# A Mamba and sparse-expert block on 8 cores: three products by C of the selective scan made by VectorE instead of GpSimd

**Profiler page.** The page is one execution under the profiler, slowest core; times in us unless marked ns, Lnnn a source line. Parts: engine busy times, 40 slices in busy tenths (PEclk is TensorE's granted clock), DMA queues, the critical chain, the costliest instruction groups (busy, mean ns, idle before and its releaser), DMA issues.

```text
span 340.4 us, 4446 instructions; the slowest of 8 cores (333.2 to 340.4 us)
## 1 busy us (share of the span) xinstructions
PE 293.6 (86%) x1505; PEld 238.8 (70%) x1505; DVE 266.9 (78%) x325; ACT 219.1 (64%) x497; POOL 278.9 (82%) x179
## 2 busy tenths in 40 slices
PE   7899399969794979999597987959999799899895
PEld 7776268757672778887476875848888678767674
DVE  1488897988899898799887857799989688334663
ACT  4477669887297943689698608985487307634570
POOL 4890798999999997899999999999999957610163
PEclk9999879989799785999989998987999999999999
DMA  7965929211303203020302312030312000000100
GB/s 188 286 204 75 275 91 165 90 65 62 125 2 122 93 32 127 0 108 18 123 22 102 124 66 90 33 121 5 123 36 77 0 2 0 2 0 2 46 3 31
DMA packets 10097, 26.69 MB, mean 78 GB/s; under 512 B 1173, under 2 KB 3608, under 8 KB 9882
## 3 DMA queue, kind: packets, MB, share of 16 engines
q1 hardware_dynamic: 10070, 26.40, 25.6%
q10 hardware_dynamic: 4, 0.00, 0.0%
HBM read 25.74 MB, written 0.66 MB: 78 GB/s over the span
## 4 chain that ended last, share of the span: by engine, by line
POOL 37%; PE 23%; DVE 14%; issue 12%; ACT 10%; DMA 3%; DVEq 0%; POOLq 0%; ACTq 0%
POOL h L588 23%; POOL h L600 10%; PE y_ps L1149 5%; DVE h L1474 4%; DVE decay_ps L1474 4%; PE decay_ps L1247 3%; ACT decay_ps L844 3%; DMA bc_all<-bc_scratch 2%; PE work_ps L1163 2%; PE work_ps L1280 2%; POOL u L569 2%; PE work_ps L1080 2%; PE decay_ps L1297 1%; PE decay_ps L1080 1%; PE decay_ps L1236 1%
## 5 line engine op out<-in xcount | busy, mean ns | idle before, releaser
L588 POOL TENSOR_TENSOR h<-u,bc_all 128x1024 f32<-128x1024 f32 x63 | 148.7, 2386 | 15.0 <-DVE h L1687 10.4
L1149 PE MATMUL y_ps<-h,ident 128*128 128x256 f32 x512 | 130.0, 406 | 5.7 <-POOL h L600 5.7
L1149 PEld LDWEIGHTS y_ps<-h,ident 128*128 128x128 f32 x512 | 102.3, 204 | 24.1 <-POOL h L600 8.3
L844 ACT ACTIVATE decay_ps<-dt,neg_a 128x255 f32<-128x255 f32 x256 | 105.9, 460 | 6.6 <-DVE h L1474 6.4
L1474 DVE TENSOR_TENSOR_SCAN h<-decay_ps,h 128x1024 f32<-128x1024 f32 x32 | 73.1, 2283 | 13.2 <-POOL h L588 7.4
L1474 DVE TENSOR_TENSOR_SCAN decay_ps<-decay_ps,h 128x1024 f32<-128x1024 f32 x32 | 73.2, 2287 | 8.2 <-ACT decay_ps L844 8.0
L600 POOL TENSOR_TENSOR h<-h,bc_all 128x1024 f32<-128x1024 f32 x32 | 75.8, 2370 | 0.5 <-DVE h L1474 0.5
L1487 DVE TENSOR_TENSOR h<-decay_ps,bc_all 128x1024 f32<-128x1024 f32 x32 | 39.2, 1224 | 2.2
L1080 PE MATMUL work_ps<-h_t,in_w_sb 128*128 128x256 f32 x112 | 29.1, 412 | 3.6 <-ACT z L787 2.7
L632 POOL TENSOR_TENSOR h<-first_picked,h 128x512 bf16<-128x512 f32 x8 | 10.6, 1348 | 25.4 <-ACT h L894 25.4
L1080 PEld LDWEIGHTS work_ps<-h_t,in_w_sb 128*128 128x128 f32 x112 | 23.3, 211 | 8.3 <-ACT z L787 3.1
(11 more groups left out here) (185 smaller groups left out, 365.9 us busy)
## 6 DMA issues: line engine op xcount, KB each, us to landing
bc_all<-bc_scratch SPq DMA_DIRECT2D x32, 512.0 KB, 3.8
in_w_sb<-in_w_dram SPq DMA_DIRECT2D x4, 512.0 KB, 12.1
h<-wmod_dram SPq DMA_DIRECT2D x1, 1024.0 KB, 14.5
out_w_sb<-out_w_dram SPq DMA_DIRECT2D x1, 1024.0 KB
xproj_sb<-xproj_dram SPq DMA_DIRECT2D x1, 640.0 KB, 11.5
x_buf<-x_dram SPq DMA_DIRECT2D x2, 256.0 KB, 7.3
h<-wmod_dram SPq DMA_DIRECT2D x1, 512.0 KB, 5.9
dt_w_sb<-dt_w_dram SPq DMA_DIRECT2D x1, 512.0 KB, 12.8
```

Of the source, the lines that this page charges most:

```text
L588: pool.tensor_tensor(states(s), u[d][:, j:j + 1, :].broadcast_to([P, SQ, T]), b_all[:, q % 2], ALU.mult).then_inc(w_done, 1)
L844: last = act.activation(decay_ps[:, k % 2, i, lo:hi], dt[d][:, j, lo:hi], ACT.Exp, scale=neg_a[:, d, j, SQ * q + i:SQ * q + i + 1])
L1149: last = pe.matmul(y_ps[:, j, :], ident[:], states(s)[:, i, :], start=False, stop=(q == NQ - 1 and i == SQ - 1), skip_group_check=True)
```

**Timings so far.**

- time, median of 3 runs: 341.19 us (340.07 to 342.33)
- profiled execution: time, span of its slowest core: 342.21 us, 340.4 us
- spans of the 8 cores: 333.2 to 340.4 us
- TensorE busy: 293.6 us (86%)
- GpSimd busy: 278.9 us (82%)
- VectorE busy: 266.9 us (78%)
- ScalarE busy: 219.1 us (64%)
- chain that ended last, by engine: GpSimd 37%, TensorE 23%, VectorE 14%, issue 12%, ScalarE 10%

**Computes.**

```python
def _selective_scan(xi, dt, Bm, Cm, A, D):
    def step(h, inp):
        dt_t, B_t, C_t, x_t = inp
        dA = jnp.exp(dt_t[..., None] * A)
        h = dA * h + (dt_t * x_t)[..., None] * B_t[:, None, :]
        y = jnp.einsum('bds,bs->bd', h, C_t)
        return (h, y)
    ...
    return jnp.swapaxes(ys, 0, 1) + xi * D
def _mamba(x, in_w, conv_w, conv_b, xproj_w, dt_w, dt_b, A_log, D, out_w):
    ...
    y = _selective_scan(xi, dt, Bm, Cm, -jnp.exp(A_log), D)
    y = y * jax.nn.silu(z)
    return jnp.einsum('bld,ed->ble', y, out_w)
...
h = jax.nn.gelu(jnp.einsum('blf,df->bld', img_patches, w_in) + b_in, approximate=False)
fwd = _mamba(h, ...)
bwd = _mamba(jnp.flip(h, 1), ...)
r = _layernorm(fwd + jnp.flip(bwd, 1) + h, ln_g, ln_b)
out = jnp.einsum('bld,ed->ble', r, w_out) + b_out
...
x = x + ga * attention(norm(x))
x = x + gb * experts(norm(x))     # logits, top 2 of 8, gathered and scattered products
```

**Patch.** Steps 31, 47 and 63 are no longer GpSimd's. At these three the scan writes to PSUM and VectorE makes the product by C right behind it. The second hunk keeps ScalarE writing the zero column of the decays exactly where the buffer was overwritten two steps earlier; at odd and even steps this comes out as before. Every count that waits use is worked out from `by_pool`, so they follow.

```diff
+BY_VECTOR = (31, 47, 63)
...
 def by_pool(s):
 
-    return s % 2 == 1
+    return s % 2 == 1 and s not in BY_VECTOR
...
                 lo, hi = (1, T) if d == FWD else (0, T - 1)
-                if k < 2 or not by_pool(s):
+                if k < 2 or not by_pool(s - 2):
                     first = 0 if d == FWD else T - 1
                     act.activation(decay_ps[:, k % 2, :, first:first + 1], zeros[:, :, None], ACT.Copy)
```

**Outcome.** Change in run time: -1.3%.

The changed kernel takes 337.37 us (median of 4 runs, 335.70 to 339.48) against 341.76 us (340.07 to 342.57) for the kernel before: a ratio of 0.9873, 95% interval 0.9843 to 0.9903, or 4.4 us less by the medians. The profiled execution took 335.70 us; its cores' spans are 331.6 to 333.9 us, and core 1 is the slowest.

What follows compares the result with a forecast made beforehand. GpSimd was taken to set the pace through most steps, with VectorE denser from step 47 until step 61. The terms -2.0 - 2.3 + 1.2 = -3.1 us took 341.2 to 338.1 us, range 335.2 to 341.6.

Steps and rivals of the forecast that it cites:

- within 1%: Whole kernel: time within 1% of before, chance 0.52, against 0.40 for faster and 0.08 for slower by over 1%.
- GpSimd sets the pace; VectorE has spare time: Most steps: GpSimd never idles, VectorE waits about 1 us every other scan; 7.1 us leaves GpSimd, 3.7 us reaches VectorE.
- Step 31: GpSimd goes on 2.3 us earlier, backlogged VectorE catches up by about step 45: 1.4 to 2.3 us gained, 2.0 likeliest.
- Step 47: VectorE's 1.42 us wait for TensorE swallows the product; GpSimd's saving shows later at the gates, up to 2.3 us gained.
- Step 63: End of the steps: the new product stands ahead of VectorE's expert products, which TensorE waits for last: 1.2 us lost.
- The strongest way to the other side: Steps 46 to 60: VectorE binds, both gains are lost, all three added products show, 3.7 us, giving 344.9 us.

**Why the prediction was right.**

The prediction had 338.1 us as the likeliest time (335.2 to 341.6), a gain of 3.1 us; 337.37 us was measured, 4.4 us or 1.3% (0.97% to 1.57%) below the kernel before. The favoured class by a small margin was "within 1%", and there it missed: the gain was over 1%. The main cause of the gain is that GpSimd, which is never idle between steps 32 and 45 nor, before the change, between steps 49 and 62, has one elementwise product fewer in each of these two stretches. Each became shorter by about one product: 44.69 to 42.37 us and 47.94 to 45.77 us (medians of the 8 cores), where one product takes 2.36 us on GpSimd. With the products moved but an unused 1.90 us operation in their places the two stretches were 44.23 and 47.52 us, and the time was 342.05 us against 342.56 us before.

**GpSimd sets the pace; VectorE has spare time (right, the spare time only for a part of the steps).** VectorE makes the same product in 1.22 us. On the slowest core before it had waited 0.6 to 1.1 us for GpSimd at each of its five scans of odd steps from 35 to 43, but not once from step 46 to step 60. That GpSimd sets the pace there too is shown by the stretch, which fell when product 47 was moved. The Trainium skill, page "GPSIMD Engine Reference", section "Key points", says that for elementwise work VectorE is about twice as fast; the trace agrees with 2.36 against 1.22 us.

**Step 31: 2.0 us gained, 1.4 to 2.3 (right on GpSimd's part, the catching up only on half of the cores).** It was expected that VectorE, behind a convolution, would use up its wait of 1.06 us before scan 35 and catch up by step 45, where a layer norm waits. Scan 35 did start no earlier, counted from GpSimd's subtraction in step 32: 9.78 us after it before, 9.72 us in the changed kernel. GpSimd lost its whole product, -2.32 us on the median core, and with this product alone moved the same stretch took 42.37 us. At the layer norm of step 45 GpSimd had no wait for VectorE on four cores; on the other four it waited 0.6 to 0.7 us, so that 1.6 to 1.7 us were left. With this product alone moved it was again four cores. Timeline of the changed kernel, core 2:

```profile
197.62 0.56 POOL L548 TENSOR_TENSOR r_rstd<-r_var,minus_half 128x1 f32<-128x1 f32 x1 [0.67 <-DVE r_var L1429]
```

In both kernels these were exactly the cores on which TensorE's granted clock had fallen some 15 us earlier (0.50 between 182 and 184 us here). The match holds on all 16 cores of the two kernels, but it is a count, not a tested cause.

**Step 47: the added product is swallowed by a 1.42 us wait for TensorE, and up to 2.3 us come back at the gates (gain right, the first half only partly).** The stretch to the gates fell by 2.17 us. It is not the full 2.36 us on most cores: on seven of eight GpSimd now waits 0.4 to 0.6 us for TensorE's sum in it, and on the one that does not wait the stretch fell by 2.31 us. GpSimd's waits between 140 and 262 us on the slowest core (us in total, times, longest):

```profile
POOL h L590 <- PE y_ps L1151: 0.6, 1, 0.6
POOL r_rstd L548 <- DVE r_var L1429: 0.3, 1, 0.3
```

The 1.42 us wait was there only because TensorE was slow just before (see the stretch between steps 45 and 49 below): the three cores that kept the full clock there had no such wait before. So on such cores the added product shows. It is the second line: GpSimd waits 0.3 us for VectorE's variance in step 49 on all seven cores of the changed kernel that kept the full clock between steps 45 and 49, and had no such wait on the three such cores before, nor on any core with step 31's product alone moved. That stretch rose from 16.2 us (three cores before) to 16.5 us on three of the seven and to 17.2 us on the four that also have the wait at step 45.

**Step 63: 1.2 us lost (right in direction, too large).** It cost 0.84 us: 8.75 to 9.59 us from the first expert product of step 62 to the last gating of y, and 8.76 us again with GpSimd making this product. The term took the whole duration of the product, as it held that TensorE's next expert group waits last for VectorE's expert products. Before the change that group had no wait. Timeline of the kernel before, core 5:

```profile
274.41 1.99 PE L1149 MATMUL y_ps<-h,ident 128*128 128x256 f32 x8 [0.79 <-POOL h L600]
274.68 1.26 DVE L1569 TENSOR_TENSOR first_picked<-work_ps,first_picked 128x512 f32<-128x512 f32 x2
276.24 0.60 PE L1226 MATMUL work_ps<-gate_t,weighted_t 128*128 128x256 bf16 x4
```

VectorE's products were done at 275.94 us, and TensorE started the group at 276.24 us, right behind its sum of step 61. So the first part of VectorE's delay fell on a busy TensorE: counted from the start of that sum, VectorE's products began 1.27 us later in the changed kernel (0.27 us before, 1.54 us after), and 0.83 us of it reached the next sum.

**What the sum left out.** The two gains and the loss add up to -2.32 - 2.17 + 0.84 = -3.65 us against -3.1 us forecast. The rest is in the stretch between steps 45 and 49, by 0.35 us on the median core, and in which core is the slowest. That stretch depends on whether TensorE's granted clock falls in it. Rows by window for the same 8 us on core 1 (window us, length, busy us of TensorE, weight loads, VectorE, ScalarE, GpSimd with instruction counts, then granted clock, DMA share, GB/s), first of the kernel before:

```profile
207.50:211.50 4.00, 4.00 (x10) 2.86 (x9) 3.97 (x4) 2.53 (x9) 4.00 (x3) 0.50 0.78 231
211.50:215.50 4.00, 4.00 (x14) 3.06 (x12) 1.38 (x7) 3.97 (x8) 4.00 (x3) 0.70 0.10 31
```

and of the changed kernel:

```profile
205.50:209.50 4.00, 4.00 (x20) 3.54 (x20) 3.93 (x4) 2.29 (x7) 4.00 (x3) 1.00 0.64 211
209.50:213.50 4.00, 4.00 (x18) 3.03 (x17) 3.79 (x11) 2.94 (x6) 3.98 (x3) 1.00 0.37 137
```

At 0.50, the lower of the two levels (1.2 GHz), TensorE gets 10 matmul records done in 4 us instead of 20, VectorE waits for it (1.38 us busy in the second window), and GpSimd waits in turn, 2.26 us for VectorE's variance in step 49 on that core: the stretch is 18.5 us there, 16.5 us on core 1 of the changed kernel. In the three kernels where GpSimd's time in steps 31 to 45 is as before or nearly so (the kernel before, step 47 alone, the unused operation in place of the products) the clock fell there on 21 of 24 cores; in the three with step 31's product off GpSimd, on 4 of 24. The mean of the stretch is 17.93 us in the first and 17.01 us in the second, so step 31 seems to be worth some 0.9 us beyond its product. The spans of all executions point the same way: with step 31's product alone moved the mean core took 334.0 us (4 executions) against 338.3 us before (13), 4.3 us less, of which the product explains 2.3 us. That the earlier GpSimd moves the fall is a count from one profiled execution of each kernel, not a tested mechanism. What it changes ahead of the fall stays open, and so does the part of the 4.3 us that neither the product nor this stretch explains.

**The strongest way to the other side (did not happen).** It had VectorE bind in steps 46 to 60, with both gains lost and 344.9 us. With step 47's product alone moved, steps 49 to 62 took 45.74 us instead of 47.94.

**What to carry to other kernels.**

Ask of each piece of work moved off the pacing engine what the receiving engine waits for right behind it: here two moves of equal size made GpSimd's stretches 2.32 and 2.17 us shorter, of the 2.36 us that they took away, and the third cost 0.84 us, because GpSimd was no longer what was waited for and the new work stood ahead of something that was. The version without the third move had the lower median, 336.56 against 337.37 us, and 1.0 us less as the mean over cores, though the two were not timed beside each other; the stretch at the end shows 0.8 us of it on every core. A wait that looks like slack may itself be made by a slow spell of another engine, as the 1.42 us here, which three of the eight cores did not have: look at several cores before counting on it. And a stretch between two fixed instructions, read on every core, measures a change of 0.3 us in a kernel whose runs scatter by 2 to 4 us.

**What the hardware showed.**

GpSimd's duration for the same shape was not fixed: 2.36 us for 128x1024 float32 from two buffers, 1.90 us when both inputs were the same repeated 128x128 identity. Two of its products by B took 4.68 us as a rule, but 5.13 us where VectorE ran a product with both inputs in SBUF beside them; GpSimd and VectorE in the changed kernel, core 1:

```profile
231.63 5.13 POOL L590 TENSOR_TENSOR h<-u,bc_all 128x1024 f32<-128x1024 f32 x2
```

```profile
233.18 1.37 DVE L1584 TENSOR_TENSOR h_part<-r_t,h_part 128x512 bf16<-128x512 f32 x1
```

The Trainium skill, page "GPSIMD Engine Reference", section "Specifications", says that GpSimd's SBUF interfaces are shared with VectorE, with contention when VectorE's instruction has two SBUF inputs; these two rows agree. The products by C that moved read one input from PSUM, and beside one of them (209.28 to 210.50 us in the changed kernel, core 1) GpSimd's product was not longer than its 2.36 us:

```profile
208.31 2.35 POOL L602 TENSOR_TENSOR h<-h,bc_all 128x1024 f32<-128x1024 f32 x1
```
